# Edge tiles of a graph layer's second pass: all between the parts of weight groups, marks on ScalarE

**Trace summary.** How to read it: one execution, slowest core, us unless ns; L and a number is a source line. 1 busy time by engine, 2 the same in 40 slices (tenths; PEclk the granted TensorE clock), 3 DMA queues, 4 the chain that set the end, 5 groups by cost and what they waited for, 6 DMA issues and landing times.

```text
span 2818.1 us, 32267 instructions
## 1 busy us (share of the span) xinstructions
PE 2541.9 (90%) x11586; PEld 2000.2 (71%) x11586; DVE 1240.7 (44%) x2563; ACT 781.1 (28%) x1372; POOL 1456.2 (52%) x1087
## 2 busy tenths in 40 slices
PE   6823079899999999999999999999999999999898
PEld 2313057688878887788788888887878788777577
DVE  7897034321332324426510110144444446777775
ACT  4422012212121121321311211133333333445442
POOL 4788888888887700000067730044344434666666
PEclk9555589999999999999999999999999999999799
DMA  9644555333554215226342322355555554566733
GB/s 296 96 1 1 0 98 105 44 60 59 117 120 63 31 68 172 81 75 230 112 149 83 103 78 78 108 170 157 163 159 160 160 159 145 171 189 205 196 116 127
DMA packets 204744, 331.48 MB, mean 118 GB/s; under 512 B 91500, under 2 KB 92256, under 8 KB 204606
## 3 DMA queue, kind: packets, MB, share of 16 engines
q1 hardware_dynamic: 101566, 236.97, 25.1%
q0 software_dynamic: 103040, 92.68, 21.3%
HBM read 241.10 MB, written 88.44 MB: 117 GB/s over the span
## 4 chain that ended last, share of the span: by engine, by line
PE 82%; POOL 5%; DVE 5%; issue 3%; DMA 3%; ACT 1%; DVEq 0%; SPq 0%; ACTq 0%; POOLq 0%
PE bank L863 82%; POOL wtab L641 5%; DMA wtab<-wsum,idx_w 1%; DMA land<-atab 1%; DVE same L1077 1%; DVE wide L1205 1%; DVE hT_lo L1196 1%; DVE split L1333 1%; DVE acc L1317 1%; ACT hT_hi L730 0%; DMA x<-acc 0%; ACT key_row L701 0%; DVE before L1081 0%; DMA raw<-wtab 0%; SPq L478 0%
## 5 line engine op out<-in xcount | busy, mean ns | idle before, releaser
L863 PE MATMUL bank<-wide,hT_hi 128*128 128x512 f32 (+1 forms) x5440 | 1691.9, 392 | 121.7 <-DVE wide L1205 121.6
L863 PEld LDWEIGHTS bank<-wide,hT_hi 128*128 128x128 f32 (+1 forms) x5440 | 1008.8, 186 | 365.6 <-issue 113.9
L863 PE MATMUL bank<-wide,hT_lo 128*128 128x512 f32 (+1 forms) x2720 | 1063.3, 391 | 0.0
L669 POOL DMA_INDIRECT msg<-ytab,row_r x352 | 407.7, 1158 | 616.3 <-DVE split L1333 371.7
L863 PEld LDWEIGHTS bank<-wide,hT_lo 128*128 128x128 f32 (+1 forms) x2720 | 505.8, 186 | 117.1
L1205 DVE TENSOR_TENSOR wide<-raw,wide 128x512 fp32r<-128x512 f32 x272 | 185.7, 702 | 571.9 <-ACT wide L738 571.8
L641 POOL DMA_INDIRECT wtab<-wsum,idx_w x160 | 258.8, 1617 | 91.4 <-issue 46.5
L750 ACT ACTIVATE stage<-bank 128x512 f32<-128x512 f32 (+1 forms) x180 | 107.7, 598 | 694.0 <-PE bank L863 693.9
L793 ACT ACTIVATE split<-msg,inv_r 128x512 fp32r<-128x512 f32 x352 | 247.5, 719 | 166.0 <-PE bank L863 147.0
L648 POOL DMA_INDIRECT edge_tab<-edge_code,edge_pos x160 | 261.3, 1633 | 56.8 <-issue 56.8
L641 POOL DMA_INDIRECT atab<-cnt_a,idx_a x160 | 256.4, 1602 | 48.7 <-issue 47.8
(11 more groups left out here) (178 smaller groups left out, 1563.0 us busy)
## 6 DMA issues: line engine op xcount, KB each, us to landing
ytab<-stage SPq DMA_DIRECT2D x144, 256.0 KB, 2.7
raw<-in_L_gnn_weight SPq DMA_DIRECT2D x128, 256.0 KB, 5.1
counts_raw<-atab SPq DMA_DIRECT2D x30, 640.0 KB, 4.4
land<-atab SPq DMA_DIRECT2D x30, 640.0 KB
x<-acc SPq DMA_DIRECT2D x27, 512.0 KB, 5.4
atab<-zeros SPq DMA_DIRECT2D x2, 6400.0 KB, 54.3
wtab<-zeros SPq DMA_DIRECT2D x2, 4096.0 KB, 22.1
raw<-wtab SPq DMA_DIRECT2D x32, 256.0 KB, 6.0
```

What stands on the lines that cost most here:

```text
L669: pool.indirect_dma_start(out=msg[:, i % MSG_SLOTS, :], out_offset=None, in_=ytab[half], in_offset=bass.IndirectOffsetOnAxis(ap=row_r[:, t ...
L863: return nc.tensor.matmul(o, l, r, start=start, stop=stop, **kw)
```

**Old kernel.**

| what | before |
|---|---|
| median of three (us) | 2826.51 (2826.08 to 2828.23) |
| profiled execution (us) | 2819.8, span 2818.1 |
| TensorE matmul busy | 2541.9 us, 90% |
| VectorE busy | 1240.7 us, 44% |
| ScalarE busy | 781.1 us, 28% |
| GpSimd busy | 1456.2 us, 52% |
| chain that ended last | PE 82%, POOL 5%, DVE 5% |

**Task.**

```python
def _rgcn(x, edge_index, edge_type, weight, root, bias):
    src, dst = (edge_index[0], edge_index[1])
    msgs = x[src]
    out = x @ root + bias
    for r in range(weight.shape[0]):
        mask = (edge_type == r).astype(x.dtype)
        sums = jax.ops.segment_sum(msgs * mask[:, None], dst, num_segments=n)
        cnt = jax.ops.segment_sum(mask, dst, num_segments=n)
        mean = sums / jnp.maximum(cnt, 1.0)[:, None]
        out = out + mean @ weight[r]
    return out
u = _rgcn(x, edge_index, edge_type, weight, root, bias)
z = jnp.concatenate([u, x], axis=1) @ w_gate + b_gate
h = jnp.tanh(u) * z + x * (1.0 - z)
```

**Change tried.** All 176 tiles of the second pass are spread evenly over the 150 places from 1128 to 1277, so that some places have two. In this pass ScalarE makes the marks in two activations, the absolute value of (position - destination) and then ReLU of (1 - that), with the rounding of the message between them. VectorE keeps making the marks in the first pass. The splits of the second half of the first `gate_u` weights move from behind the last groups to behind the first two transposed chunks. The removed `EDGE_AT` was a dictionary from a place to its tile.

```diff
-FIRST_PASS, SECOND_PASS = PARTS * (REL + TILES * RELATIONS + 3), PARTS * (ROOT + 2)
-EDGE_AT = {}
+PLACES = PARTS * GATE_U + 1
+EDGE_AT = [[] for _ in range(PLACES + 2)]
 for _t in range(EDGE_TILES):
-    EDGE_AT[FIRST_PASS + _t * (PARTS * ROOT - FIRST_PASS) // EDGE_TILES] = _t
-    EDGE_AT[SECOND_PASS + _t] = EDGE_TILES + _t
-PLACES = max(EDGE_AT) + 2
+    for _pass, _from, _to in ((0, PARTS * (REL + TILES * RELATIONS + 3), PARTS * ROOT), (1, PARTS * (ROOT + 2), PARTS * GATE_U - 2)):
+        EDGE_AT[_from + _t * (_to - _from) // EDGE_TILES].append(EDGE_TILES * _pass + _t)
...
@@ ScalarE, split_msg_hi @@
-                nc.scalar.activation(split[:, i % SPLIT_SLOTS, 0, :], msg[:, i % MSG_SLOTS, :], ACT.Copy,
-                                     scale=inv_r[:, t:t + 1]).then_inc(split_hi, 1)
+                hi, one = split[:, i % SPLIT_SLOTS, 0, :], one_hot[:, i % SPLIT_SLOTS, :]
+                if i < EDGE_TILES:
+                    nc.scalar.activation(hi, msg[:, i % MSG_SLOTS, :], ACT.Copy, scale=inv_r[:, t:t + 1]).then_inc(split_hi, 1)
+                    return
+
+                nc.scalar.activation(one, iota_r[:, :], ACT.Abs, bias=minus_dst[:, t:t + 1]).then_inc(marks_begun, 1)
+                nc.scalar.activation(hi, msg[:, i % MSG_SLOTS, :], ACT.Copy, scale=inv_r[:, t:t + 1])
+                act.wait_ge(marks_begun, i - EDGE_TILES + 1)
+                nc.scalar.activation(one, one.bitcast(FP32), ACT.Relu, scale=-1.0, bias=1.0).then_inc(split_hi, 1)
...
-                if p + 2 in EDGE_AT:
-                    split_msg_hi(EDGE_AT[p + 2])
-                for j in (weight_prep(p) if group <= GATE_U else ()):
+                for i in EDGE_AT[p + 2]:
+                    split_msg_hi(i)
+                for j in (weight_prep(p) if group < GATE_U else ()):
                     split_wide_hi(j)
 
             turn_hi(5, 0)
             turn_hi(5, 1)
             for i in range(2 * TILES):
-                for j in (weights_at(GATE_U + i) if i else ()):
+                for j in weights_at(GATE_U + i):
                     split_wide_hi(j)
...
@@ TensorE @@
-                if p in EDGE_AT:
-                    sum_edges(EDGE_AT[p])
+                for i in EDGE_AT[p]:
+                    sum_edges(i)
...
@@ VectorE, split_msg_lo @@
-                V.tensor_scalar(one_hot[:, at_slot, :], iota_r[:, :], dst_r[:, t:t + 1], None, ALU.is_equal)
+                if i < EDGE_TILES:
+                    V.tensor_scalar(one_hot[:, at_slot, :], iota_r[:, :], dst_r[:, t:t + 1], None, ALU.is_equal)
```

More of the change, by code:

```diff
@@ L71 @@
 SLOTS, MSG_SLOTS, SPLIT_SLOTS, STAGE_SLOTS, REST_SLOTS = 12, 6, 3, 4, 4
-FIRST_PASS, SECOND_PASS = PARTS * (REL + TILES * RELATIONS + 3), PARTS * (ROOT + 2)
-EDGE_AT = {}
+PLACES = PARTS * GATE_U + 1
+EDGE_AT = [[] for _ in range(PLACES + 2)]
 for _t in range(EDGE_TILES):
-    EDGE_AT[FIRST_PASS + _t * (PARTS * ROOT - FIRST_PASS) // EDGE_TILES] = _t
-    EDGE_AT[SECOND_PASS + _t] = EDGE_TILES + _t
-PLACES = max(EDGE_AT) + 2
-assert len(EDGE_AT) == 2 * EDGE_TILES and PLACES > PARTS * GATE_U
+    for _pass, _from, _to in ((0, PARTS * (REL + TILES * RELATIONS + 3), PARTS * ROOT), (1, PARTS * (ROOT + 2), PARTS * GATE_U - 2)):
+        EDGE_AT[_from + _t * (_to - _from) // EDGE_TILES].append(EDGE_TILES * _pass + _t)
 ADD_NO = {}
 for _p in range(PLACES):
-    if EDGE_AT.get(_p - 1, 0) % 2:
-        ADD_NO["edge", EDGE_AT[_p - 1] // 2] = len(ADD_NO) + 1
+    for _i in EDGE_AT[_p - 1]:
+        if _i % 2:
+            ADD_NO["edge", _i // 2] = len(ADD_NO) + 1
     if _p % PARTS == 0 and ROOT < _p // PARTS <= GATE_X:
@@ L298, in build @@
         dst_r = place("dst_r", [P, EDGE_TILES], FP32)
+        minus_dst = place("minus_dst", [P, EDGE_TILES], FP32)
         at[0] = y_at
@@ L388, in build @@
         split_hi = sem("split_hi")
+        marks_begun = sem("marks_begun")
         split_ready = sem("split_ready")
@@ L1293, in decode @@
                 V.tensor_copy(dst_r[:, :], code_i[:, :])
+                V.tensor_scalar(minus_dst[:, :], code_i[:, :], -1.0, None, ALU.mult)
                 V.tensor_copy(kind_f[:, :], type_r[:, :])
@@ L1383, in _ @@
                 group, part = divmod(p, PARTS)
-                if EDGE_AT.get(p - 1, 0) % 2:
-                    add_edges(EDGE_AT[p - 1] // 2)
+                for i in EDGE_AT[p - 1]:
+                    if i % 2:
+                        add_edges(i // 2)
                 if part == 0 and ROOT < group <= GATE_X:
@@ L1408, in _ @@
                     decode()
-                if p + 1 in EDGE_AT:
-                    split_msg_lo(EDGE_AT[p + 1])
-                for j in (weight_prep(p) if group <= GATE_U else ()):
+                for i in EDGE_AT[p + 1]:
+                    split_msg_lo(i)
+                for j in (weight_prep(p) if group < GATE_U else ()):
                     if j < EDGE_TABLE_TILES:
```

**Forecast.** TensorE was taken to bound the kernel where the change acts: 39.4 - 1.2 - 11.3 = 26.9 us saved, perhaps 0.5 us more from the clock, 2 us allowed for stalls, giving 2801 us, range 2795 to 2814.

**Outcome.** About level: a run takes 0.27% less time than it did.

The changed kernel takes 2817.19 us (median of 15 runs, 2809.46 to 2824.82); the kernel before took 2825.37 us beside it (15 runs, 2820.93 to 2828.76). The ratio is 0.9973, 95% interval 0.9963 to 0.9982: faster by 0.27%, 8 us where 25 were forecast, and outside the range of 2795 to 2814 us.

What follows compares the result with a forecast made beforehand.

Steps and rivals of the forecast that it cites:

- What is removed: Second pass, last interleaved tile to first transpose: the 39.4 us stretch of 24 edge tiles disappears, except about 1.2 us.
- 1.2 us that would stay: Between the last group and the first transpose: one add and its release remain, about 1.2 us.
- What is added: Second pass, between the parts: the 24 tiles cost TensorE 24 x 0.47 = 11.3 us.
- the stalls: Second pass: ScalarE should fit, with short stalls where a place has two tiles; 2 us allowed.
- 0.5 had been allowed: Transposes behind the second pass, paced by ScalarE and VectorE: a gain of perhaps 0.5 us from a higher clock.
- ScalarE's time: Second pass: 1.50 us a tile, 294 us with evictions and weight splits against TensorE's 290; merely binding costs 5 to 12 us.
- The strongest way to the other side: ScalarE's marks: absolute value reloads the table each tile, 1283 ns twice, adding 450 us, time about 3250 us; held unlikely.
- TensorE run without gaps in the second pass: Second pass until the last group of the gate's x block: TensorE without gaps, 1.85 us a place with one tile.

**Why the prediction was wrong.**

The forecast was 2801 us, 25 us less than before; the changed kernel took 2817 us against 2825 beside it, 8 us less. (A block is the product with one half of a weight matrix, ten groups of nodes long; a place is the time of six of its matmuls, and an edge tile or two go behind each place.)

- **What is removed was right.** The prediction took away 39.4 us between the last interleaved tile and the first transpose, less 1.2 us that would stay. Nothing stays: in the changed kernel the transposes start where the last group's matmuls end, at 2682.45 us.
- **What is added was right.** 24 tiles at 0.47 us each between the parts, 11.3 us; in the trace of the changed kernel a tile still costs 0.47 us.
- **The term that was mis-sized is the stalls**, for which the prediction allowed 2 us "where a place has two tiles". In the second pass the delay over the matmuls' own time is 25 us, against 3 before. 19.1 of it lie in the first eight places of three blocks (3.6 before); the other 6 lie about half in places with two tiles and half in places with one. With 22 us in place of the 2, the prediction's sum gives a gain of 5 us; the traces have 9, because nothing of the 1.2 us stayed and the work behind the pass ended some 3 us sooner, where 0.5 had been allowed.
- **The main cause** is the order of work on ScalarE and VectorE at these block starts. The last four weight pieces of a block are split there just ahead of their use, behind the edge tiles that the same turn of ScalarE's loop splits, and the even spreading put a place with two tiles right there in all three blocks. TensorE then waits for weights (2.42 and 1.33 us at one block start), and, from a microsecond behind the first wait, runs 6.8 us at half the clock, the level of 1.2 GHz (the granted clock is 0.51 in the 7 us from 2520). With the weight splits put ahead of the edge tiles, and nothing else changed, the kernel took 2793.2 us where before took 2821.9, ratio 0.9904, and the delay at the block starts fell from 19.1 to 3.2 us. With the two-tile places moved away from the block starts instead, the delay fell to 2.5 us and the ratio to 0.9937. Either alone removes it, so it takes both: the order and the place with two tiles. No run changed the order on one of the two engines alone; in the trace VectorE stands idle for ScalarE's pieces.
- **ScalarE's time was the wrong worry.** The prediction asked whether marks and splits fit into ScalarE's total, and they do: three activations of 400, 709 and 294 ns, starting 1.1 us apart from tile to tile when nothing holds them, and 236 of 328 us busy in the second pass. With the marks back on VectorE and the new places kept, 13.2 us of the delay were left; with the marks on ScalarE and one tile a place as before, there were 3.3 us, and the time was that of before (0.9995, interval 0.9986 to 1.0005). The marks lengthen the wait, by some 6 of the 19.1 us, and do not make it.
- **The strongest way to the other side did not come.** ScalarE loads its table three times over the span after as before, so the absolute value needs no load. The Trainium skill has this on the page "ScalarE: Activation LUTs", section "Table sets: the hidden batching unit": cheap functions, abs and relu among them, are in every set; the trace agrees.
- **Why it could be missed.** The prediction had TensorE run without gaps in the second pass, but the trace before had the sign: at each of these block starts TensorE already waited up to 0.5 us for split weights. Such a wait leaves no slack: what ScalarE does longer ahead of the splits lands on it. The Trainium skill states the reason on the page "PSUM — Partial Sum Buffer", section "Engine vs sequencer instructions": the queues of ScalarE and VectorE are strictly first in, first out. This trace agrees: weight splits start only after the tile ahead of them has waited 0.54 us for its gathered rows, or 2.09 us for TensorE.

What stays open: how much of the delay the late gathers caused. They do not look like its main part: at the first of the three block starts ScalarE waited for no gathered rows, and the delay was 5.1 us; at the other two it waited 2.1 us (1.53 and 0.54) and 1.8 us for them ahead of the weight splits, and the delays were 6.8 and 7.2 us. No run took the gathers alone away, and none put the weight splits first with the marks on VectorE, so whether the marks on ScalarE are worth anything then is not shown.

**What to carry to other kernels.**

When work is interleaved into an engine's program, ask for each of its neighbours how soon its result is needed: an engine with a quarter of its time free (ScalarE here was busy 236 of 328 us) still delays what stands behind the new work. Before spreading work evenly, look for short existing waits on the pacing engine (here 0.5 us for weights at each block start): they mark the places with no slack, where the urgent work belongs first or the extra work must not go.

**What was not expected of the hardware.**

A wait of TensorE for weights cost more than itself. In the changed kernel the granted clock fell to half for 6.8 us behind one of 2.42 us, and was 0.96 over the whole block of 85 us; a pair of matmuls there took 1.22 us where the pair right behind the wait took 0.73. At an earlier block start the clock fell for 3.4 us, although no single idle stretch ahead of it was longer than 1 us:

```profile
2432.85 0.73 PE L871 MATMUL bank<-wide,hT_hi 128*128 128x512 f32 x2 [0.77 <-DVE wide L1213]
...
2434.78 1.22 PE L871 MATMUL bank<-wide,hT_hi 128*128 128x512 f32 x2 [0.96 <-DVE wide L1213]
```

(The granted clock is 0.66 from 2434 to 2439 us.)

With the weight splits put ahead of the edge tiles, where the longest wait for weights from 2420 to 2640 us was 0.6 us, the clock stayed at 1.00 in all four blocks of the pass; the last two (span, us, busy us of TensorE, its weight loads, VectorE, ScalarE and GpSimd, granted clock, DMA share, GB/s):

```profile
2503.00:2581.00 78.00, 77.36 (x334) 61.72 (x333) 54.32 (x80) 63.92 (x158) 49.25 (x48) 1.00 0.69 210
2581.00:2657.00 76.00, 75.65 (x326) 60.38 (x326) 50.71 (x74) 58.85 (x145) 40.70 (x38) 1.00 0.72 201
```
